# Second attention: even heads keep float32 probabilities as TensorE weights, odd heads keep two float16 parts

## The diff under test

An even head gets one exponential, to a float32 tile `pT_full`, and no remainder; its values are a float32 matmul against a new float32 tile `v_full` of the same 17 columns (values, a column of ones, eight of zeros), so four float32 matmuls replace eight float16 ones. Odd heads stay as they were, with all remainders on GpSimd. VectorE takes none, and the rule that gave it some is gone. GpSimd fills `v_full` with two memsets and one copy ahead of the steps. The rings of tiles become four deep for `pT_full`, `pT_hi` and `pT_lo` and two deep for `pT`.

```diff
-        pT = area[:, 0:4 * QT * S].rearrange("p (m n) -> p m n", m=4)
-        pT_hi = area[:, 4 * QT * S:7 * QT * S].bitcast(F16).rearrange("p (m n) -> p m n", m=6)
-        pT_lo = area[:, 7 * QT * S:10 * QT * S].bitcast(F16).rearrange("p (m n) -> p m n", m=6)
+        v_full = sb("v_full", [P, NT, NG, VW])
+        pT_full = area[:, 0:4 * QT * S].rearrange("p (m n) -> p m n", m=4)
+        pT = area[:, 4 * QT * S:6 * QT * S].rearrange("p (m n) -> p m n", m=2)
+        pT_hi = area[:, 6 * QT * S:8 * QT * S].bitcast(F16).rearrange("p (m n) -> p m n", m=4)
+        pT_lo = area[:, 8 * QT * S:10 * QT * S].bitcast(F16).rearrange("p (m n) -> p m n", m=4)
...
-        def vector_splits(n, j):
-            return j == 0 and (n < 2 or n >= (B - 1) * NG - 2 or n % 4 == 3)
...
# GpSimd
+            nc.gpsimd.memset(v_full[:, :, :, DK:DK + 1], 1.0)
+            nc.gpsimd.memset(v_full[:, :, :, DK + 1:VW], 0.0)
+            nc.gpsimd.tensor_copy(v_full[:, :, :, 0:DK], v1[:].rearrange("p t (g j) a -> p t g j a", j=2)[:, :, :, 0, :]).then_inc(g_vpart, 1)
...
-                for j in range(2):
-                    if n < B * NG and not vector_splits(n, j):
-                        m = 2 * n + j
-                        pool.wait_ge(a_phi, m + 1)
-                        nc.gpsimd.tensor_tensor(pT_lo[:, m % 6, :], pT[:, m % 4, :], pT_hi[:, m % 6, :], ALU.subtract).then_inc(g_plo, 1)
+                if n < B * NG:
+                    pool.wait_ge(a_phi, n + 1)
+                    nc.gpsimd.tensor_tensor(pT_lo[:, n % 4, :], pT[:, n % 2, :], pT_hi[:, n % 4, :], ALU.subtract).then_inc(g_plo, 1)
...
# TensorE, scores_T
-                if m >= 2:
-                    pe.wait_ge(a_phi, m - 1)
+                if n:
+                    pe.wait_ge(a_pfull if j == 0 else a_phi, n)
...
# TensorE, values
-                if vector_splits(n, j):
-                    pe.wait_ge(v_plo, low_done(n, j, True))
-                else:
-                    pe.wait_ge(g_plo, low_done(n, j, False))
+                pe.wait_ge(a_pfull if j == 0 else g_plo, n + 1)
...
-                        mm(o, pT_hi[:, m % 6, at], v, start=begin, stop=False)
-                        ins = mm(o[:, 0:DK + 1], pT_lo[:, m % 6, at], v[:, 0:DK + 1], start=False, stop=end)
+                        if j == 0:
+                            ins = mm(o, pT_full[:, n % 4, at], v_full[:, QT * b + kt, g, :], start=begin, stop=False)
+                            continue
+                        mm(o, pT_hi[:, n % 4, at], v, start=False, stop=False)
+                        ins = mm(o[:, 0:DK + 1], pT_lo[:, n % 4, at], v[:, 0:DK + 1], start=False, stop=end)
...
# ScalarE, probs
-                for j in range(2):
-                    m = 2 * n + j
-                    act.wait_ge(p_s2, m + 1)
-                    if n >= 2:
-                        vector = vector_splits(n - 2, j)
-                        act.wait_ge(v_plo if vector else g_plo, low_done(n - 2, j, vector))
-                    fn(pT[:, m % 4, :], bank[:, 4 + j, :], ACT.Exp).then_inc(a_exp, 1)
-                    if n >= 3:
-                        act.wait_ge(p_pv, m - 5)
-                    fn(pT_hi[:, m % 6, :], bank[:, 4 + j, :], ACT.Exp).then_inc(a_phi, 1)
+                act.wait_ge(p_s2, 2 * n + 1)
+                if n >= 4:
+                    act.wait_ge(p_pv, 2 * (n - 4) + 1)
+                fn(pT_full[:, n % 4, :], bank[:, 4, :], ACT.Exp).then_inc(a_pfull, 1)
+                act.wait_ge(p_s2, 2 * n + 2)
+                if n >= 2:
+                    act.wait_ge(g_plo, n - 1)
+                fn(pT[:, n % 2, :], bank[:, 5, :], ACT.Exp).then_inc(a_exp, 1)
+                if n >= 4:
+                    act.wait_ge(p_pv, 2 * (n - 4) + 2)
+                fn(pT_hi[:, n % 4, :], bank[:, 5, :], ACT.Exp).then_inc(a_phi, 1)
...
# VectorE
-            def low_probs(m):
-                dve.wait_ge(a_phi, m + 1)
-                tt(pT_lo[:, m % 6, :], pT[:, m % 4, :], pT_hi[:, m % 6, :], ALU.subtract).then_inc(v_plo, 1)
...
-                for j in range(2):
-                    if n < N and vector_splits(n, j):
-                        low_probs(2 * n + j)
```

More of the change, by code:

```diff
@@ L166, in score_bank @@
             return 6 + w % 2 if w < first else (w - first) % 3
-        def vector_splits(n, j):
-            return j == 0 and (n < 2 or n >= (B - 1) * NG - 2 or n % 4 == 3)
-        def low_done(n, j, vector):
-            return sum(vector_splits(k, i) == vector for k in range(n + 1) for i in range(2) if (k, i) <= (n, j))
         def ffn_bank(b, i):
@@ L211, in build @@
         p_s1, v_max, v_nm, p_nm, a_nm = sem("p_s1"), sem("v_max"), sem("v_nm"), sem("p_nm"), sem("a_nm")
-        p_s2, a_exp, a_phi, v_plo, g_plo, p_pv, v_o1, p_o1T, v_o1T = [sem(n) for n in
-                                                                        ("p_s2", "a_exp", "a_phi", "v_plo", "g_plo", "p_pv", "v_o1", "p_o1T", "v_o1T")]
+        p_s2, a_pfull, a_exp, a_phi, g_plo, p_pv, v_o1, p_o1T, v_o1T = [sem(n) for n in
+                                                                         ("p_s2", "a_pfull", "a_exp", "a_phi", "g_plo", "p_pv", "v_o1", "p_o1T", "v_o1T")]
         a_absv, g_absv, v_vscale = sem("a_absv"), sem("g_absv"), sem("v_vscale")
@@ L393, in _ @@
             own(nc.gpsimd.tensor_copy(v_parts[:, :, :, 0:DK], v1[:]))
-            nc.gpsimd.tensor_tensor(v_parts[:, :, :, DK + 1:VW], v1[:], v_parts[:, :, :, 0:DK], ALU.subtract).then_inc(g_vpart, 1)
+            nc.gpsimd.tensor_tensor(v_parts[:, :, :, DK + 1:VW], v1[:], v_parts[:, :, :, 0:DK], ALU.subtract)
+            nc.gpsimd.memset(v_full[:, :, :, DK:DK + 1], 1.0)
+            nc.gpsimd.memset(v_full[:, :, :, DK + 1:VW], 0.0)
+            nc.gpsimd.tensor_copy(v_full[:, :, :, 0:DK], v1[:].rearrange("p t (g j) a -> p t g j a", j=2)[:, :, :, 0, :]).then_inc(g_vpart, 1)
             residual(0)
@@ L1206, in divide @@
                     dve.wait_ge(p_o1T, b)
+                if 2 * b + g:
+                    dve.wait_ge(v_o1, 2 * b + g)
                 own(cp(o_sum[:], o[:, :, :, DK + 1:VW]))
```

## What the kernel has to compute

```python
q = (query @ Wq + bq).reshape(B, S, H, Dk).transpose(0, 2, 1, 3)   # B 4, S 256, H 16, Dk 8
k = (key @ Wk + bk).reshape(B, S, H, Dk).transpose(0, 2, 1, 3)
v = (value @ Wv + bv).reshape(B, S, H, Dk).transpose(0, 2, 1, 3)
scores = jnp.einsum('bhqd,bhkd->bhqk', q, k) / jnp.sqrt(jnp.float32(Dk))
attn = jax.nn.softmax(scores, axis=-1)
out = jnp.einsum('bhqk,bhkd->bhqd', attn, v)
return out.transpose(0, 2, 1, 3).reshape(B, S, D) @ Wo + bo
```

## Where the time went without the edit

| What | Value |
|---|---|
| Time, median of 3 runs | 298.22 us (297.68 to 299.03) |
| Span of the profiled execution | 296.5 us |
| TensorE busy | 218.6 us (74%), 2026 matmuls |
| VectorE busy | 231.1 us (78%) |
| ScalarE busy | 185.3 us (62%) |
| GpSimd busy | 145.8 us (49%) |
| Second exponential, to float16 (L893) | 64 times, 39.6 us busy |
| Remainders on GpSimd (L403) | 47 times, 55.1 us busy |
| TensorE's share of the chain that ended last | 21% |

### One profiled run, no edit

The page is one execution under the profiler, slowest core; times in us unless marked ns, Lnnn a source line. Parts: engine busy times, 40 slices in busy tenths (PEclk is TensorE's granted clock), DMA queues, the critical chain, the costliest instruction groups (busy, mean ns, idle before and its releaser), DMA issues.

```text
span 296.5 us, 5548 instructions
## 1 busy us (share of the span) xinstructions
PE 218.6 (74%) x2026; PEld 157.3 (53%) x2026; DVE 231.1 (78%) x483; ACT 185.3 (62%) x325; POOL 145.8 (49%) x126
## 2 busy tenths in 40 slices
PE   2629770995986989998799738739868976885826
PEld 2317540863653666765577614427656764674715
DVE  0988861979999998998999995937978788577350
ACT  3253960587672896868788306856957987888302
POOL 1870103869998000398900011764987687446110
PEclk9969996588797999999999975655575895586577
DMA  6994000000000454000800000170000000000000
GB/s 179 319 280 109 3 0 0 0 3 0 0 3 0 153 93 75 2 0 2 153 10 2 1 6 0 55 109 6 0 2 8 2 19 9 0 20 0 3 18 18
DMA packets 11650, 12.34 MB, mean 42 GB/s; under 512 B 844, under 2 KB 8506, under 8 KB 11626
## 3 DMA queue, kind: packets, MB, share of 16 engines
q1 hardware_dynamic: 11626, 12.02, 16.5%
HBM read 9.72 MB, written 2.20 MB: 40 GB/s over the span
## 4 chain that ended last, share of the span: by engine, by line
PE 21%; DVE 14%; POOL 8%; issue 8%; DMA 5%; ACT 4%; SPq 1%; POOLq 0%; DVEq 0%; ACTq 0%
PE bank L574 4%; DMA w_raw<-q_scr 4%; DVE nm L1133 3%; PE bank L655 3%; PE bank L715 3%; DVE xn L952 2%; DMA q_scr<-part 2%; POOL fw_t L368 1%; POOL fw L369 1%; DVE acc L1113 1%; SPq L283 1%; DVE area L1215 1%; ACT area L890 1%; POOL area L403 1%; ACT area L893 1%
## 5 line engine op out<-in xcount | busy, mean ns | idle before, releaser
L403 POOL TENSOR_TENSOR area<-area 128x512 f16<-128x512 f32 x47 | 55.1, 1190 | 32.0 <-ACT area L893 32.0
L1104 DVE SCALAR_TENSOR_TENSOR area<-area,sc 128x512 f16<-128x512 f32 x64 | 62.3, 994 | 4.8 <-ACT area L805 4.1
L816 ACT ACTIVATE area<-bank,cols,sc 128x512 f32<-128x512 f32 x64 | 49.4, 774 | 25.0 <-PE bank L501 15.1
L516 PE MATMUL bank<-w_hi,area 128*128 128x128 f16 (+1 forms) x256 | 49.2, 227 | 8.4 <-DVE area L1104 8.3
L1133 DVE TENSOR_REDUCE nm<-bank 128x2 f32<-128x512 f32 x64 | 41.7, 683 | 12.4 <-PE bank L574 12.4
L890 ACT ACTIVATE area<-bank 128x512 f32<-128x512 f32 x64 | 39.5, 617 | 15.1 <-PE bank L655 10.7
L517 PE MATMUL bank<-w_lo,area 128*128 128x128 f16 (+1 forms) x256 | 48.7, 226 | 0.0
L518 PE MATMUL bank<-w_hi,area 128*128 128x128 f16 (+1 forms) x256 | 48.7, 226 | 0.0
L313 POOL TENSOR_TENSOR rstd<-vps,minus_half 128x4 f32<-128x4 f32 (+1 forms) x10 | 10.1, 1014 | 77.4 <-DVE vps L946 70.2
L893 ACT ACTIVATE area<-bank 128x512 f16<-128x512 f32 x64 | 39.6, 619 | 0.0
L574 PE MATMUL bank<-k_st,w_raw 96*128 96x256 bf16 x128 | 30.3, 337 | 9.7 <-DVE nm L1133 6.2
(11 more groups left out here) (193 smaller groups left out, 458.1 us busy)
## 6 DMA issues: line engine op xcount, KB each, us to landing
w_raw<-in_L_ffn_W SPq DMA_DIRECT2D x1, 2048.0 KB, 9.2
k_st<-k_scr SPq DMA_DIRECT2D x12, 128.0 KB
w_raw<-q_scr SPq DMA_DIRECT2D x12, 128.0 KB, 4.3
k_scr<-part SPq DMA_DIRECT2D x1, 768.0 KB, 3.6
q_scr<-part SPq DMA_DIRECT2D x2, 384.0 KB, 2.8
ctx_sb<-in_ctx SPq DMA_DIRECT2D x1, 512.0 KB, 4.2
x_sb<-in_x SPq DMA_DIRECT2D x1, 512.0 KB, 5.5
fw<-in_L_ffn_W SPq DMA_DIRECT2D x2, 256.0 KB, 3.3
```

The source lines that it names most:

```text
L403: nc.gpsimd.tensor_tensor(pT_lo[:, m % 6, :], pT[:, m % 4, :], pT_hi[:, m % 6, :], ALU.subtract).then_inc(g_plo, 1)
L516: mm(o, h_hi[:, par, c, tok], hi, start=(c == 0 and t == 0), stop=False)
L816: fn(h_raw[:, c, :], bank[:, c, :], ACT.Gelu, scale=col(DESC), bias=cols[:, bass.ds(R_B1 + e * FC + c, 1)]).then_inc(a_gelu, 1)
L1104: stt(h_lo[:, par, c, :], h_raw[:, c, :], col(SH), h_hi[:, par, c, :], ALU.mult, ALU.subtract).then_inc(v_hlo, 1)
```

## On the chip

Change in run time: +7.0%.

The kernel became slower. It takes 1.070 times the time before (interval 1.064 to 1.076), which is about 319 us against 298.5 us. Three of its six executions took 318.5 to 320.8 us, on which this ratio rests, and three took 327.0 to 327.9 us with a lower mean TensorE clock (0.732 to 0.737 against 0.753 to 0.758), one of which is the execution profiled here (span 325.9 us).

The account below looks back on a forecast made before the run. TensorE was taken to bound the kernel from 200 to 217 us, with VectorE and ScalarE limiting too later. By stretches, 5 + 2.5 - 1.5 + 2 - 1 = 7 us slower gave 305 us, range 293 to 313 us.

Parts of the forecast that it names:

- Step 1: From 200 to 217 us TensorE bounds the kernel, its matmuls running head after head; eight even heads cost 5 us.
- Step 2: Even heads' four float32 value matmuls take 0.86 us a head at half clock, 0.65 us more than before.
- Step 3: TensorE's clock is 0.50 from 200 to 217 us, 0.94 from 230 to 245 us; 230 to 247 us gives 1.5 us back.
- Step 4: Relieved ScalarE and VectorE give back 1.5 us from 217 to 230, 1.5 us to 247, 1 us from 262 to 277.
- The way to the other side: Denser TensorE work lifts the clock to full from 200 us on; kernel ends near 290 us; chance of faster 0.26.

## Review

### Why the prediction was wrong: a float32 matmul was priced at half, and the clock stayed low

The kernel took 1.070 times the time before, about 319 us; 305 us had been predicted, with a range of 293 to 313 us. The direction was right and the size was not.

**The main cause.** The even heads' float32 value matmuls make TensorE the limit of nearly the whole attention, and they do so at a clock of 0.50: four of them take 1.52 us a head there, where eight float16 ones had taken 0.19 us. Three kernels take the loss apart. With the even heads' float32 matmuls replaced by eight float16 ones, all else as changed, the kernel took 287.65 us. With float32 weights kept, but 128 moving columns in place of 17, it took 290.69 us, its clock at 0.89 from 200 to 215 us and at 1.00 from 215 to 275 us. With 17 columns written to the same unused place it took 319.27 us, with the clock at 0.50 for most of the steps. So the change without its float32 matmuls is worth 11.2 us (298.86 less 287.65 us). With float32 weights at a high clock 3 us of that are lost; this is a net figure, for the mean clock was higher than in the float16 kernel (0.893 against 0.813), which made the other matmuls shorter. And the low clock costs a further 29 us (319.27 less 290.69 us, or 27 us by the ratios 1.064 and 0.973 to the kernel before, each on its own chip). That this is the clock and not the width is seen inside the 17-column execution, where the clock rose for about 10 us: the float32 matmuls of a head went from 1.52 us at 0.50 to 0.80 us at 1.00. With 128 columns they took 0.89 us at 1.00.

**Step 1, that TensorE bounds the kernel from 200 us and that the chain runs through its matmuls: right.** The chain of the changed kernel from 206 to 213 us is TensorE alone, and from 202 to 305 us TensorE was busy for 101.77 of 103 us. The prediction let other engines pace the later steps; they did not. It also put the stretch from 180 to 200 us at nothing. The changed kernel's chain left the transfer of queries at 203.23 us, 2.6 us later than before (200.65 us), but it had the same lag at 178.5 us, ahead of the steps, and the kernel with 17 columns written to unused columns left the transfer at 201.34 us.

**Step 2, that four float32 matmuls take 0.86 us a head at half clock: the term that was mis-sized.** They take 1.52 us. The price came from a line with eleven records in 2.36 us, 0.215 us each, and the records were taken for matmuls. A float32 matmul leaves two records: the changed kernel issues 128 of these and has 256 records. An even head thus costs 1.33 us more than its float16 matmuls (1.52 less 0.19 us), not 0.65 us. The price at full clock, 0.49 us, was halved in the same way, and 0.80 us was measured. The count had been there to check, for the line that gave the price has 16 records and issues eight matmuls. With two of the four float32 matmuls left out, 0.67 us a head, the kernel took 302.18 us, near the 305 us predicted, and that with the clock at 0.63 from 230 to 245 us and 0.50 from 260 to 275 us, lower than before the change.

The Trainium skill bears on this price. The Trainium skill's page "TensorE: Matmul & The Clock Gate", section "Weight-path perf modes — Fast Weight Load (FWL) and DoubleRow", says that the fast load of weights is on for 128 weights of a type that is not FP32. The traces agree in the direction, though they don't name the way in which weights are loaded: a float16 matmul with 128x128 weights starts every 0.025 us at a clock of 0.50, and a float32 one every 0.38 us. The Trainium skill's page "FP8 and Floating Point Precision", section "TensorE Precision Notes", says that true FP32 takes four passes through the array. The traces have two records for each matmul and don't show the passes singly.

**Step 3, that the clock would be as before, low to 217 us and high from 230 to 247 us: wrong.** The prediction gave 1.5 us back from 230 to 247 us, since TensorE would have room at the high clock. From 230 to 245 us the clock had been 0.94 and now was 0.50, with TensorE busy in all of it. The clock matters much: the kernel with 128 columns pays for as many float32 weights, at 0.89 us a head, and its steps take 1.98 us where the changed kernel's take 3.44 us. How the 14 us from 305 to 319 us divide between this step and the price is not shown. The kernel with two float32 matmuls a head suggests that the price alone is enough for most of them, since it came near the time predicted at a clock lower than the one assumed, though its 0.67 us a head is also less than the 0.86 us assumed.

**Step 4, that relief of ScalarE and VectorE gives back 4 us in all: too low for the relief itself, and too high for this kernel.** The run with float16 matmuls in their place was 11.2 us faster than before; part of that may be its clock, 0.81 from 245 to 260 us against 0.51. No gain of this kind is seen in the changed kernel, where one exponential of ScalarE waits 47.3 us and VectorE's row maxima 38.3 us for TensorE's scores between 190 and 310 us.

**The way to the other side** was that denser TensorE work lifts the clock and the kernel ends near 290 us. In the changed kernel TensorE's work was denser and the clock stayed at 0.50. The kernel with 128 columns had the high clock and took 290.69 us. That its time is the one named is in part luck, for it is another kernel, and its step took 1.98 us and not about 1.6 us.

What stays open is what lifts the clock. TensorE was busy by the profile for 100 us with the clock at 0.50. With one bfloat16 matmul of 240 columns after each float32 one the clock was 0.50 from 230 to 245 us and 0.87 from 260 to 275 us, and the kernel took 317.26 us. In the kernel with 17 columns written to unused columns the clock rose as well, from 0.50 to 1.00 soon after 250 us, without any added matmul. In both, eight records of the feed-forward's float32 matmuls had run just before, but the changed kernel ran the same from 250.8 us on and its clock stayed at 0.50.

### What to carry to other kernels

Price a matmul from a line whose number of issues you know from the code, and divide by issues, not by records: a float32 matmul had two records each. A float32 tile as the stationary operand of a matmul with few moving columns costs many times a float16 one (0.38 against 0.025 us here, at a clock of 0.50), so saving an exponential and a subtraction elsewhere pays only where TensorE has that much room. And where a change makes TensorE's work longer, don't assume that the clock stays as the trace of before shows it: say what the sum would be with all of it at the lower level.

### What the runs showed of the hardware

- A busy TensorE and a high granted clock are two things. With float32 weights and 17 moving columns TensorE was busy for 101.77 of 103 us at 0.50; with the same weights and 128 columns the clock was 1.00 from 230 to 245 us, and the kernel was 29 us faster while doing more.
- The time of float32 weights follows the clock: four matmuls of 17 columns take 1.52 us at 0.50 and 0.80 us at 1.00, in one execution.
- The pace of float16 matmuls with few columns doesn't follow the clock. At 0.50, a pair of them (17 and 9 columns) starts every 0.05 us, and so it does at 1.00 in the kernel whose float32 matmuls have 128 columns:

```profile
217.91 0.03 PE bank L674
217.93 0.02 PE bank L675
217.96 0.03 PE bank L674
217.98 0.02 PE bank L675
```

- Wide moving operands hide in the load of float32 weights: 240 columns behind a float32 matmul added 0.07 us at a clock of 0.50 (0.45 against 0.38 us), where two bfloat16 matmuls of 256 columns by themselves take 0.43 us.
